# Attention operands kept on chip: two fp32r parts, 24 rows a head, four heads in row tiles

**Profiler page.** The page is one execution under the profiler, slowest core; times in us unless marked ns, Lnnn a source line. Parts: engine busy times, 40 slices in busy tenths (PEclk is TensorE's granted clock), DMA queues, the critical chain, the costliest instruction groups (busy, mean ns, idle before and its releaser), DMA issues. The chain is left out here.

```text
span 467.5 us, 6562 instructions; the slowest of 8 cores (460.1 to 467.5 us)
## 1 busy us (share of the span) xinstructions
PE 391.1 (84%) x2422; PEld 210.3 (45%) x2422; DVE 280.0 (60%) x596; ACT 226.8 (49%) x447; POOL 81.8 (18%) x91
## 2 busy tenths in 40 slices
PE   4403989999999999999998968867999999994772
PEld 1200113233232423333332256545999999993531
DVE  5812999887888788787850004344544455686335
ACT  1210007667667677676678812415555534652332
POOL 6520000001010030601010131223333324222000
PEclk9955558999999999999999969979999999995755
DMA  6135529200000000000000000000000000000000
GB/s 186 44 120 149 158 74 314 63 1 1 1 2 1 1 2 0 3 0 2 2 1 2 1 0 0 2 1 1 1 1 1 1 0 1 1 0 3 0 0 22
DMA packets 9232, 13.64 MB, mean 29 GB/s; under 512 B 2896, under 2 KB 6832, under 8 KB 8496
## 3 DMA queue, kind: packets, MB, share of 16 engines
q1 hardware_dynamic: 8192, 11.52, 8.0%
q10 hardware_dynamic: 1008, 1.71, 1.2%
HBM read 11.32 MB, written 1.84 MB: 28 GB/s over the span
## 5 line engine op out<-in xcount | busy, mean ns | idle before, releaser
L336 ACT ACTIVATE b_probs<-b_score_ps 128x512 f32<-128x512 f32 x256 | 134.8, 606 | 102.6 <-PE b_score_ps L467 102.6
L377 DVE TENSOR_REDUCE b_half_max<-b_max_ps 128x1 f32<-128x512 f32 x256 | 158.3, 682 | 29.7 <-PE b_max_ps L403 29.7
L403 PE MATMUL b_max_ps<-held_k,held_q 96*128 96x512 bf16 x256 | 107.6, 424 | 28.2 <-DMA held_k<-scratch_parts 23.5
L467 PE MATMUL b_score_ps<-held_q,held_k 98*128 98x512 bf16 x256 | 95.7, 387 | 2.5 <-ACT b_probs L336 2.3
L454 PE MATMUL b_out_ps<-b_probs,held_v 128*9 128x512 f32 x512 | 66.9, 595 | 1.5 <-ACT b_outs L321 0.6
L403 PEld LDWEIGHTS b_max_ps<-held_k,held_q 96*128 96x128 bf16 x256 | 25.4, 99 | 74.9 <-DVE b_half_max L377 36.8
L467 PEld LDWEIGHTS b_score_ps<-held_q,held_k 98*128 98x128 bf16 x256 | 25.1, 101 | 70.9 <-ACT b_probs L336 38.8
L301 POOL TENSOR_TENSOR held_attended<-b_outs,b_inverses 128x512 f32<-128x512 f32 x8 | 10.4, 1299 | 228.4 <-ACT b_inverses L327 228.4
L1008 DVE SCALAR_TENSOR_TENSOR d_state<-d_state,held_keep,d_ps 128x512 f32<-128x512 f32 x14 | 10.5, 748 | 30.6 <-PE d_ps L1085 29.6
L847 ACT ACTIVATE d_qkv<-d_ps 128x256 f32<-128x256 f32 x32 | 11.9, 382 | 29.8 <-DVE d_by_sin L920 29.8
L1027 PE MATMUL d_ps<-held_w_high,held_xt_high 128*128 128x512 f32 x48 | 21.5, 448 | 1.1 <-POOLq L817 1.1
(11 more groups left out here) (164 smaller groups left out, 508.1 us busy)
## 6 DMA issues: line engine op xcount, KB each, us to landing
held_q<-scratch_parts SPq DMA_DIRECT2D x12, 192.0 KB
held_k<-scratch_parts SPq DMA_DIRECT2D x12, 192.0 KB
scratch_parts<-a_parts SPq DMA_DIRECT2D x4, 384.0 KB, 2.6
b_wqkv<-in_wqkv SPq DMA_DIRECT2D x1, 1536.0 KB, 9.5
a_xt<-in_xT SPq DMA_DIRECT2D x2, 256.0 KB, 6.7
a_cos<-in_cos ACTq DMA_DIRECT2D x1, 512.0 KB, 7.8
a_sin<-in_sin ACTq DMA_DIRECT2D x1, 512.0 KB, 8.4
held_w<-in_w SPq DMA_DIRECT2D x2, 256.0 KB, 8.2
```

What stands on the lines that cost most here:

```text
L336: nc.scalar.activation(probs[:, n % PROBS], score_ps[:, n % BANKS], ACT.Exp, scale=float(1.0 / np.sqrt(np.float32(HD)))).then_inc(probs_re ...
L377: nc.vector.tensor_reduce(half_max[:, u % 2, hh, qb, keys:keys + 1], max_ps[:, m % BANKS], AX.X, ALU.max).then_inc(max_read, 1)
L403: nc.tensor.matmul(max_ps[:, m % BANKS], q[0:PRODUCT_ROWS, j, hh, first:first + P], k_[0:PRODUCT_ROWS, j, hh, keys * N:(keys + 1) * N], st ...
L467: nc.tensor.matmul(score_ps[:, n % BANKS], k_[0:PRODUCT_ROWS + SHIFTS, j, h, kb * P:(kb + 1) * P], q[0:PRODUCT_ROWS + SHIFTS, j, h, half * ...
```

**Old kernel.**

- Median of 3 runs: 467.85 us (466.38 to 468.25)
- Profiled execution: 469.33 us, span of its slowest core 467.5 us
- Spans of the eight cores: 460.1 to 467.5 us
- Granted TensorE clock, mean of a core: 0.885 to 0.896
- TensorE busy: 391.1 us (84% of the span)
- VectorE busy: 280.0 us (60%)
- ScalarE busy: 226.8 us (49%)
- GpSimd busy: 81.8 us (18%)
- Stage one and the loads after it: 0 to 43 us
- Maxima alone: 43 to 70 us
- Maxima and scores side by side: 70 to 239 us
- Scores alone, and the last unit's end: 239 to 274 us
- The later blocks: 274 to 467.5 us

**Task.**

```python
q, k, v = x @ wq.T + bq, x @ wk.T + bk, x @ wv.T + bv        # split into 16 heads of 8
q = q * cos + rotate_half(q) * sin
k = k * cos + rotate_half(k) * sin
scores = jnp.einsum('bhqd,bhkd->bhqk', q, k) / jnp.sqrt(jnp.float32(hd))
attn = jax.nn.softmax(scores, axis=-1)
out = jnp.einsum('bhqk,bhkd->bhqd', attn, v)
x = _layernorm(x + out @ wo.T + bo)
# then: feed-forward 128 -> 512 -> 128, a retention layer of 8 heads, three cycles of a coupled layer
```

**Patch.** The two stages become one. The trip through HBM is dropped: each rotated operand is split on chip into a high part (rounded to fp32r, a 32-bit format) and a low part, the rest. Selection matrices, built by GpSimd from the identity, put these parts by matmul on 24 rows a head: for keys high, low, high, and for queries high, high, low, so three products instead of nine. ScalarE copies the placed rows out of PSUM; rows 24 and 25 hold the ones for the maximum. Four heads of a group lie at partitions 0, 32, 64 and 96, and a product of one head uses 24 or 26 of these rows. In a step, the maximum's head is two further on than the score's. Three placements come before the first maximum; the other thirteen, and the value projection with its bias as a product, come between the 44 leading maxima. Cosines and sines are loaded in halves, the value bias as one row.

```diff
-PARTS = 3
-TWO_ONES = 1.0019378662109375
 
 
 SHIFTS = 2
-PRODUCT_ROWS = 96
+PRODUCT_ROWS = 3 * HD
...
-def project_and_split(nc, io, scr, held):
...
+def attend(nc, io, held):
...
+    QUERY, KEY = 0, 1
+
+    SIDES = ((KEY, 0), (KEY, 1), (QUERY, 1), (QUERY, 0))
+    PLACED = [(i, j) for j in range(GROUPS) for i in range(3)] + [(3, j) for j in range(GROUPS)]
+
+    FIRST = 3
+    BETWEEN = [("place", 3), ("place", 4), ("place", 5), ("value", 0), ("place", 6), ("place", 7), ("place", 8), ("value", 1)]
+    BETWEEN += [("place", t) for t in range(9, len(PLACED))]
...
+        high, low = sb("a_high", [P, len(SIDES), N], F32R), sb("a_low", [P, len(SIDES), N], F32R)
+        place = sb("a_place", [P, 2, 2, GROUPS * P], F32R)
+        unit_rows = sb("a_unit_rows", [P, 1])
+        q, k_ = sb("b_q", [P, GROUPS, SEQ], F32R), sb("b_k", [P, GROUPS, SEQ], F32R)
...
-            return u, i // (2 * UQ), i // 2 % UQ, i % 2
+            return u, (i + 2) % GH, i // GH // 2, i // GH % 2
+
+        def rows_of(h, count):
+            return slice(32 * h, 32 * h + count)
...
+            sp.dma_start(w[:, 2:4], io["w0"][:, 2:4]).then_inc(weights_loaded[KEY], 16)
             for k in range(2):
-                for z in range(2):
-                    sp.wait_ge(held["parts_stored"][z][k], 16)
-            sp.wait_ge(held["rows_set"], 2)
-            by_row = [scr["parts"][z].rearrange("(s d h) t -> d s h t", s=PARTS, d=HD) for z in range(2)]
-
-            def load(j):
-                heads = slice(j * GH, (j + 1) * GH)
-                for s in range(PARTS):
-                    rows = slice(s * PARTS * HD, (s + 1) * PARTS * HD)
-                    sp.dma_start(q[rows, j], by_row[0][:, s, heads].unsqueeze(1).broadcast_to([HD, PARTS, GH, SEQ])).then_inc(operands_loaded[j], 16)
-                    sp.dma_start(k_[rows, j], by_row[1][:, :, heads]).then_inc(operands_loaded[j], 16)
+                sp.dma_start(xt[:, k], io["xT"][:, k * N:(k + 1) * N]).then_inc(x_loaded[k], 16)
+            sp.dma_start(w[:, 0:2], io["w0"][:, 0:2]).then_inc(weights_loaded[QUERY], 16)
+            sp.dma_start(w[:, 4], io["w0"][:, 4]).then_inc(value_weights_loaded, 16)
+            sp.dma_start(bv[:], io["bv"][0:1]).then_inc(value_weights_loaded, 16)
+            sp.dma_start(held["of_sum"][:], io["of_sum"]).then_inc(sums_loaded, 16)
...
-                    sp.dma_start(q[PRODUCT_ROWS + s:PRODUCT_ROWS + s + 1, j, :, half * N:(half + 1) * N],
-                                 shift_t[s * GH:(s + 1) * GH, u % 2]).then_inc(shift_loaded[u % 2], 16)
-
-            for j in range(GROUPS):
...
+            def take_low(i):
+                pool.wait_ge(high_ready, i + 1)
+                nc.gpsimd.tensor_tensor(low[:, i], turned[:, i], high[:, i].bitcast(F32), ALU.subtract).then_inc(low_ready, 1)
...
+            nc.gpsimd.memset(ones[:], 1.0).then_inc(ones_set, 1)
+            nc.gpsimd.memset(place[:].bitcast(F32), 0.0).then_inc(cleared, 1)
+            nc.gpsimd.memset(v[:], 1.0).then_inc(ones_set, 1)
+            pool.wait_ge(ident_loaded, 16)
+            pool.wait_ge(cleared, 1)
+            by_head = identf[:].rearrange("p (d g) -> p g d", g=HEADS)
+            for z, part, slot in ((KEY, 0, 0), (KEY, 0, 2), (KEY, 1, 1), (QUERY, 0, 0), (QUERY, 0, 1), (QUERY, 1, 2)):
+                nc.gpsimd.tensor_copy(place[:, z, part].rearrange("p (g r) -> p g r", r=32)[:, :, slot * HD:(slot + 1) * HD],
+                                      by_head).then_inc(place_ready, 1)
+            for i in range(len(SIDES)):
+                take_low(i)
...
+            act.dma_start(bias[:], io["bias0"]).then_inc(bias_loaded, 16)
+            for k in range(2):
+                for t, name in ((cos, "cos0"), (sin, "sin0")):
+                    act.dma_start(t[:, k * N:(k + 1) * N], io[name][:, k * N:(k + 1) * N]).then_inc(angles_loaded[k], 16)
+                if k == 0:
+                    act.dma_start(identf[:], io["ident"]).then_inc(ident_loaded, 16)
+
+            def take_high(i):
+                act.wait_ge(turned_ready, i + 1)
+                nc.scalar.activation(high[:, i], turned[:, i], ACT.Copy).then_inc(high_ready, 1)
+
+            def read_placed(t):
+                i, j = PLACED[t]
+                z, k = SIDES[i]
+                act.wait_ge(placed, t + 1)
+                if z == KEY:
+                    nc.scalar.activation(k_[:, j, k * N:(k + 1) * N], score_ps[:, t % BANKS], ACT.Identity,
+                                         bias=unit_rows[:, 0:1]).then_inc(place_read, 1)
+                else:
+                    nc.scalar.activation(q[:, j, k * N:(k + 1) * N], score_ps[:, t % BANKS], ACT.Copy).then_inc(place_read, 1)
+
+            def read_value(k):
+                act.wait_ge(value_done, k + 1)
+                if k == 0:
+                    act.wait_ge(ones_set, 2)
+                nc.scalar.activation(v[:, k * CPT:(k + 1) * CPT, :, 0:HD], misc_ps[:].rearrange("p (c h d) -> p c h d", c=CPT, d=HD),
+                                     ACT.Copy).then_inc(value_read, 1)
...
+            take_high(0)
+            take_high(1)
+            act.wait_ge(rows_ready, 1)
+            read_placed(0)
+            take_high(2)
+            read_placed(1)
+            take_high(3)
+            read_placed(2)
+            for what, n in BETWEEN:
+                (read_placed if what == "place" else read_value)(n)
...
+            for i, (z, k) in enumerate(SIDES):
+                at = slice(k * N, (k + 1) * N)
+                plain, other = (max_ps[:, 0], max_ps[:, 1]) if i % 2 == 0 else (max_ps[:, 2], misc_ps[:])
+                dve.wait_ge(angles_loaded[k], 2 * 16)
+                dve.wait_ge(projected, i + 1)
+                nc.vector.scalar_tensor_tensor(out=cos_part[:, i % 2], in0=plain, scalar=bias[:, 2 * z:2 * z + 1],
+                                               in1=cos[:, at], op0=ALU.add, op1=ALU.mult)
+                nc.vector.scalar_tensor_tensor(out=sin_part[:, i % 2], in0=other, scalar=bias[:, 2 * z + 1:2 * z + 2],
+                                               in1=sin[:, at], op0=ALU.add, op1=ALU.mult).then_inc(angled, 1)
+                dve.wait_ge(angled, i + 1)
+                nc.vector.tensor_tensor(turned[:, i], cos_part[:, i % 2], sin_part[:, i % 2], ALU.add).then_inc(turned_ready, 1)
+                if i == 0:
+                    dve.wait_ge(ident_loaded, 16)
+                    nc.vector.tensor_reduce(unit_rows[:], identf[:].rearrange("p (h r) -> p h r", r=32)[:, :, PRODUCT_ROWS:PRODUCT_ROWS + SHIFTS],
+                                            AX.XY, ALU.add).then_inc(rows_ready, 1)
...
+            def project(i):
+                z, k = SIDES[i]
+                plain, other = (max_ps[:, 0], max_ps[:, 1]) if i % 2 == 0 else (max_ps[:, 2], misc_ps[:])
+                pe.wait_ge(weights_loaded[z], 16)
+                pe.wait_ge(x_loaded[k], 16)
+                if i >= 2:
+                    pe.wait_ge(angled, i - 1)
+                nc.tensor.matmul(plain, w[:, 2 * z], xt[:, k], start=True, stop=True)
+                nc.tensor.matmul(other, w[:, 2 * z + 1], xt[:, k], start=True, stop=True).then_inc(projected, 1)
+
+            def place_rows(t):
+
+                i, j = PLACED[t]
+                z = SIDES[i][0]
+                pe.wait_ge(low_ready, i + 1)
+                if t >= BANKS:
+                    pe.wait_ge(place_read, t - BANKS + 1)
+                for part, source in enumerate((high, low)):
+                    last = nc.tensor.matmul(score_ps[:, t % BANKS], place[:, z, part, j * P:(j + 1) * P], source[:, i],
+                                            start=(part == 0), stop=(part == 1))
+                last.then_inc(placed, 1)
+
+            def project_values(k):
+                if k:
+                    pe.wait_ge(value_read, k)
+                else:
+                    pe.wait_ge(value_weights_loaded, 2 * 16)
+                    pe.wait_ge(ones_set, 1)
+                nc.tensor.matmul(misc_ps[:], ones[:], bv[:], start=True, stop=False)
+                for c in range(CPT):
+                    last = nc.tensor.matmul(misc_ps[:, c * P:(c + 1) * P], xt[:, k, c * P:(c + 1) * P], w[:, 4], start=False, stop=(c == CPT - 1))
+                last.then_inc(value_done, 1)
...
-                nc.tensor.matmul(max_ps[:, m % BANKS], q[0:PRODUCT_ROWS, j, hh, first:first + P],
-                                 k_[0:PRODUCT_ROWS, j, hh, keys * N:(keys + 1) * N], start=True, stop=True).then_inc(max_done, 1)
+                nc.tensor.matmul(max_ps[:, m % BANKS], q[rows_of(hh, PRODUCT_ROWS), j, first:first + P],
+                                 k_[rows_of(hh, PRODUCT_ROWS), j, keys * N:(keys + 1) * N], start=True, stop=True).then_inc(max_done, 1)
...
+            for i in range(len(SIDES)):
+                project(i)
+            pe.wait_ge(place_ready, 6)
+            for t in range(FIRST):
+                place_rows(t)
+            pe.wait_ge(sums_loaded, 16)
             for m in range(LEAD):
```

(118 more changed lines are left out.)

**Predicted.** Two stretches were to carry the sum: the way to the first maximum, and 212 side-by-side steps, where VectorE would then bind. 467.85 - 20 (start) + 2 (lead) - 24 (side by side) - 2 (tail) gave about 424 us, range 408 to 450.

**Outcome.** The edit cost 17.6% of the run time.

The changed kernel takes 548.97 us (median of 4 runs, 548.24 to 551.15) against 467.13 us before on the same chip: a ratio of 1.1757, 95% interval 1.1712 to 1.1802. It is slower by about 82 us. In the profiled execution the slowest core spans 546.2 us, and the mean granted TensorE clock of a core is 0.680 to 0.720 instead of 0.885 to 0.896.

The account below looks back on a forecast made before the run.

Parts of the forecast that it names:

- The start: Way to the first maximum product: without the HBM trip it begins near 22 us instead of 42.99, 20 us gained.
- The maxima alone: Lead of 44 maxima before the first score: stays at VectorE's pace; placements and values between them cost perhaps 2 us.
- Side by side: 212 steps of maxima and scores: row tiles overlap, VectorE binds at 21.8 us a unit instead of 25.4, 24 us gained.
- The scores alone: Tail of the attention, after the last maxima: stays with ScalarE, perhaps 2 us shorter.
- The way to slower: Lighter TensorE work holds the clock at 0.50 throughout: four steps 3.7 us, end near 500 us; slower given 0.05.
- The fallback: Side-by-side steps: if row tiles don't overlap, only the start is gained, about 448 us.

**Why the prediction was wrong.**

**The main cause.** The change took products of 96 rows apart into products of 24 and 26 rows, and with those TensorE was granted half its clock, 1.2 of 2.4 GHz, for most of the attention. With the products over all 128 rows (each score then the sum of four heads') and everything else as changed, the clock between maxima and scores was 1.00 and the kernel took 466.4 us instead of 549. The clearest pair was made in the kernel before: with 24 rows a product it took 605.7 us at a clock of 0.50 for most of it, with TensorE busy 49.85 of 50 us; with 72 rows added that are zeros on the side of the queries it took 460.8 us at 1.00.

**The start: right.** The forecast was a first maximum near 22 us instead of 43, without the trip through HBM. It came at 21.5 us.

**The maxima alone: mis-sized.** Placements and values between the leading maxima were put at 2 us more. The stretch grew from 27.4 to 43.4 us: at half clock two placement products and two maxima take 1.87 us (25.22 to 27.09 in the trace after), and this stretch is bound by TensorE, no longer by VectorE. With 128 rows the same stretch ran at a higher clock and took 31.4 us.

**Side by side: the step that failed.** The forecast let a score overlap another head's maximum, put four steps at 1.9 us of TensorE, and let VectorE bind at 21.8 us a unit, 24 us less in all. It took the clock of 1.00 as given. The products did overlap, four starting within 0.01 us. But at 0.50 four steps took 4.16 us against 2.83 before, and the stretch grew from 168.3 to 236.3 us. Two steps were wrong here. The first is the clock. The second would have cost most of the gain at any clock: at 1.00 the same four steps took 2.71 us, because three pairs start within 0.33 us and the fourth score then waits for ScalarE to empty one of three banks, 0.85 us after the third. By an estimate from these rounds that leaves 53 rounds x 0.12 us, about 6 us, of the 24.

The Trainium skill, on the page "TensorEngine Tiling (Array Packing)", section "PSUM Bottleneck", says that tiling speeds up TensorE but not the emptying of PSUM, which may come to bind. The trace agrees: the fourth score of a round sat behind ScalarE until 210.33, 0.88 us after the third had started.

**The scores alone: wrong in sign.** A gain of 2 us was forecast; the stretch went from 37.7 to 55.0 us, the clock being 0.50 for the second half of it, where a round took 4.03 us instead of the 2.59 at full clock earlier in it.

**The way to slower was named, with the wrong reason and too small a price.** It said that lighter TensorE work might hold the clock at 0.50, with four steps of 3.7 us and an end near 500 us. It was read from the maxima alone in the kernel before, which ran at 0.50 at VectorE's pace. That reason looks at how much of the time TensorE works. Here it was busy 18.64 of 20 us at 0.50, and in the kernel before with 24 rows a product and no row tiles it hardly paused and stayed there most of the time. What mattered first was how many rows each product takes in. Rows alone do not settle it, though: the maxima alone in the kernel before ran at 0.50 with 96 rows, 21 products in 12 us, and with 24 rows one core ran the same rounds at 1.00 from 180 to 200 us. What the clock weighs besides the rows stays open.

The Trainium skill, on the page "TensorE: Matmul & The Clock Gate", part 1, has the clock follow how busy TensorE has been. The measurement with 24 rows differs: at 0.50 with TensorE busy 49.85 of 50 us, while 96 rows in the same order had 1.00 with 48.60 of 50. The measurement decides.

**The fallback missed too.** For row tiles that do not overlap the forecast was 448 us. With 128 rows, no overlap and the clock at 1.00 it was 466.4 us: the fp32r products begin 0.23 to 0.24 us apart instead of 0.22, the second of a round 0.33 us after the first, and a round takes 3.02 us instead of 2.83. That stretch gave back 12 us and the placements 4, of the 21 us of the start.

**The order of explanations.** The first theory, that waits after overlapping row tiles lower the clock, did not stand as the main cause: the kernel before with 24 rows and no overlap had the lowest mean clocks of all, 0.651 to 0.686 a core. Row tiles by themselves helped: with 24 rows, four row tiles took 524.1 us against 605.7 with all heads on the same rows. Three added products of 128 rows in the waits of the changed kernel brought 549 down to 489.1 us, and of 24 rows to 529.3, so waits have a part in it that was not separated further.

**What to carry to other kernels.**

Splitting a contraction into row tiles of few rows lets products overlap, but before counting on it, read the granted clock of a trial: here 24 rows instead of 96 halved it most of the time, and 72 rows of zeros were cheaper than none (460.8 against 605.7 us). Where several tiles run at once, count the PSUM banks too: here a burst of three scores filled the three banks, and the fourth waited for the engine that empties them. Read the clock on every core, since one window of one core can show either level. A busy share near 100% says nothing about speed until the clock column stands beside it.

**What the runs showed of the hardware that was not expected.**

- With products of 24 and 26 rows the granted clock stayed at 0.50 although TensorE was busy 49.85 of 50 us; with 96 rows, 72 of them zeros on one side, it was 1.00 in the same order of work. These zeros did not lower it.
- The same rounds of 24 and 26 rows can run at either level: one core ran them at 1.00 from 180 to 200 us, in 2.82 us instead of 5.35. In the changed kernel's slowest core the clock rose three times side by side, each time right after 32 small products of 128 rows (at 160.3, 195.8 and 270.2 us); why not after two others was not tested.
- Three products that nobody needs, 128 rows each, in nearly every round of four steps raised the clock from 0.50 to 1.00 for most of the attention and took 60 us off the kernel.
- In row tiles, four fp32r products with weights of their own started within 0.01 us; the next on rows already in use came 0.33 us later at full clock (197.43 to 197.76). Over all 128 rows the second product of a round came 0.33 us after the first as well, and the later ones 0.23 us apart. The weight loads took 0.18 to 0.19 us in fp32r against 0.10 in bf16 at full clock.
- With 24 rows filling the waits, cores of one run differed by 38 us, 489.1 to 527.3, and in mean clock from 0.818 to 0.731, although all do the same work on the same shapes.
